# Heads split by parity over the partition halves in an attention block with a routed feed-forward

## The diff under test

The second scores are laid out anew: the halves of the partitions hold the even and the odd heads, and the columns hold, for each of the two batches, two heads of a row group. Each of the eight second-score matmuls and each of the eight subtractions of the maximum becomes two, of half the columns. The projection of the values writes even heads to one half of the partitions and odd heads to the other: four matmuls of 64x64 for each tile, where one of 128x128 was. For this `wv` is loaded as even and odd heads apart, by two DMAs. The weighted values then come out with channels in the partitions and the tokens of both batches in the columns, so that the output product is one matmul against `wox` (W_o and the nine columns for the gate's logits). The set-up of `swap`, `bmask`, `woc` and `wo4` is gone.

```diff
-            sp.dma_start(wv[:, :], W_v).then_inc(w_in, 16)
-            sp.dma_start(wo[:, :], W_o).then_inc(w_in, 16)
+            for p in range(2):
+                sp.dma_start(wv[:, p, :].rearrange("k (h d) -> k h d", d=DK),
+                             W_v.rearrange("k (h p d) -> p k h d", p=2, d=DK)[p]).then_inc(w_in, 16)
+            sp.dma_start(wox[:, 0:D], W_o).then_inc(w_in, 16)
...
+        def s2_of(o, t, b):
+            return sc[o, t, 256 + P * b:256 + P * b + P].rearrange("p (i q) -> p i q", q=S)
...
             def scores2(n):
                 c, u = n // CU, n % CU
-                for t in range(RT):
-                    for b in range(2):
-                        r, o = block_of(t, b)
-                        nc.tensor.matmul(sc[o, t, 256:512].rearrange("p (i q) -> p i q", i=HI), usel[r, u, :],
-                                         MD[c % 2][r, :, S * b:S * b + S], start=True, stop=False, skip_group_check=True)
-                for t in range(RT):
-                    for b in range(2):
-                        r, o = block_of(t, b)
-                        m = nc.tensor.matmul(sc[o, t, 256:512].rearrange("p (i q) -> p i q", i=HI),
-                                             kT[c % 3][r, tokens(n, b)], Qd[c % 3][r, :, tokens(n, b)],
-                                             start=False, stop=True, skip_group_check=True)
+                for b in range(2):
+                    for t in range(RT):
+                        for p in range(2):
+                            r, o = block_of(t, p)
+                            nc.tensor.matmul(s2_of(o, t, b), usel[r, u, :], MD[c % 2][r, p::2, S * b:S * b + S],
+                                             start=(b == 0), stop=False, skip_group_check=True)
+                for b in range(2):
+                    for t in range(RT):
+                        for p in range(2):
+                            r, o = block_of(t, p)
+                            m = nc.tensor.matmul(s2_of(o, t, b), kT[c % 3][r, tokens(n, b)], Qd[c % 3][r, p::2, tokens(n, b)],
+                                                 start=False, stop=True, skip_group_check=True)
                 m.then_inc(s2_ps, 1)
...
-                    for hh in range(2):
-                        for g in range(2):
+                    for i in range(2):
+                        for b in range(2):
                             for t in range(RT):
-                                h = HI * t + 2 * hh + g
-                                at = 32 * (H * u + h) - 16 * hh
-                                last = nc.tensor.matmul(pv[32 * t:32 * t + 32, S * g:S * g + S], vf[:, at:at + 32],
-                                                        PT[n % 2][:, h, :], start=False, stop=(hh == 1),
+                                at = 32 * (H * u + 8 * b + 2 * t + i) - 16 * i
+                                last = nc.tensor.matmul(pv[32 * t:32 * t + 32, S * b:S * b + S], vf[:, at:at + 32],
+                                                        PT[n % 2][:, HI * t + 2 * b + i, :], start=False, stop=(i == 1),
                                                         skip_group_check=True)
                 if 0 <= no < NU:
-                    for g in range(2):
-                        for t in range(RT):
-                            at = S * g + 32 * (t % 2)
-                            last = nc.tensor.matmul(pv[32 * t:32 * t + 32, 2 * P:2 * P + DX], OT[no % 2][:, at:at + 32],
-                                                    wo4[:, t // 2, g, :], start=(g == 0), stop=(g == 1), skip_group_check=True)
+                    last = nc.tensor.matmul(pv[:, 2 * P:2 * P + DX], OT[no % 2][:, :], wox[:, :], start=True, stop=True,
+                                            skip_group_check=True)
...
                     for u in range(CU):
-                        i = nc.tensor.matmul(m1[:, D * u:D * u + D], cT[:, P * u:P * u + P], wv[:, :], start=True, stop=True,
-                                             skip_group_check=True)
+                        for b in range(2):
+                            for p in range(2):
+                                i = nc.tensor.matmul(m1[S * p:S * p + S, D * u + S * b:D * u + S * b + S],
+                                                     cT[:, P * u + S * b:P * u + S * b + S], wv[:, p, :], start=True, stop=True,
+                                                     skip_group_check=True)
                     i.then_inc(v_ps, 1)
...
             def output_logits():
                 act.wait_ge(woc_ps, 1)
                 nc.scalar.activation(clog[:, :], pv[:, NX:2 * NX], ACT.Copy)
-                nc.scalar.activation(woc[:, :], pv[:, 0:NX], ACT.Copy).then_inc(woc_ok, 1)
+                nc.scalar.activation(wox[:, D:DX], pv[:, 0:NX], ACT.Copy).then_inc(wox_ok, 1)
...
-                    setup_wo()
+                    setup_turn()
                 if k == 6:
                     setup_gate_end()
-                if k == 7:
-                    setup_turn()
                 if k == 8:
                     setup_logits()
-                if k == 9:
-                    setup_logits_end()
```

More of the change, by code:

```diff
@@ L80, in gated_block @@
         ident = sb("ident", [P, P])
-        wq, wk, wv, wo = (sb(n, [P, D]) for n in ("wq", "wk", "wv", "wo"))
+        wq, wk = sb("wq", [P, D]), sb("wk", [P, D])
+        wv = sb("wv", [P, 2, S])
         wqp, wkp = sb("wqp", [P, D]), sb("wkp", [P, D])
@@ L88, in gated_block @@
         gx, tg, gf, tgf = (sb(n, [P, 1]) for n in ("gx", "tg", "gf", "tgf"))
-        wo4 = sb("wo4", [P, 2, 2, DX])
+        wox = sb("wox", [P, DX])
         wt = sb("wt", [P, 2, P])
-        woc, clog = sb("woc", [P, NX]), sb("clog", [P, NX])
-        swap = sb("swap", [P, P])
-        bmask = sb("bmask", [P, 2])
+        clog = sb("clog", [P, NX])
         kz = sb("kz", [P, 48])
@@ L188, in gated_block @@
         md_ok = sem("md_ok")
-        imask_ok, swap_ok, swap_ps, wo4_ok = (sem(n) for n in ("imask_ok", "swap_ok", "swap_ps", "wo4_ok"))
+        imask_ok = sem("imask_ok")
         s1_ps, mxa_ok, mx_ok, mT_ps, mS_ok, s2_ps, pt_ok = (sem(n) for n in ("s1_ps", "mxa_ok", "mx_ok", "mT_ps", "mS_ok", "s2_ps", "pt_ok"))
@@ L193, in gated_block @@
             sem(n) for n in ("gsq_ok", "gve_ok", "g_pay", "xw_ps", "xwT_ok", "xwt_ps", "lgx_ok"))
-        wt_ps, wt_ok, woc_ps, woc_ok, woc_sw, wox_ok, std_ok, peak_ok, lead_ok = (
-            sem(n) for n in ("wt_ps", "wt_ok", "woc_ps", "woc_ok", "woc_sw", "wox_ok", "std_ok", "peak_ok", "lead_ok"))
+        wt_ps, wt_ok, woc_ps, wox_ok, std_ok, peak_ok, lead_ok = (
+            sem(n) for n in ("wt_ps", "wt_ok", "woc_ps", "wox_ok", "std_ok", "peak_ok", "lead_ok"))
         diff_ok, ex_ok, oh_ok, cnt_ps, cnt_rd, pos_ok, gate_ok = (
@@ L203, in gated_block @@
             sem(n) for n in ("f_xn", "f_tr", "f_xT", "f_h", "f_g", "f_gtr", "f_gT", "f_o", "f_out"))
-        NQK, NWI, NWE = 4, 8, 1 + NE
+        NQK, NWI, NWE = 4, 9, 1 + NE
         def pv_turn(k):
@@ L524, in gate_weights_end @@
                 nc.scalar.activation(wc[:, 0:NE], m2[:, 0:NE], ACT.Copy).then_inc(wc_ok, 1)
-            def make_wo():
-                act.wait_ge(swap_ok, 1)
-                for b in range(2):
-                    nc.scalar.activation(wo4[:, b, b, 0:D], wo[:, :], ACT.Copy, scale=bmask[:, b:b + 1])
-            def make_wo_end():
-                act.wait_ge(swap_ps, 1)
-                for b in range(2):
-                    i = nc.scalar.activation(wo4[:, b, 1 - b, 0:D], pv[:, 0:D], ACT.Copy, scale=bmask[:, b:b + 1])
-                i.then_inc(wo4_ok, 1)
             def turned_weights():
@@ L619, in _ @@
                         act.wait_ge(pv_ps, pv_turn(CU * (s - 3) + CU - 1 + LAGV))
-                    for b in range(2):
-                        r = slice(S * b, S * b + S)
-                        i = nc.scalar.activation(V[s % 3][r, :, :, DK * b:DK * b + DK].rearrange("p u h d -> p (u h) d"),
+                    for p in range(2):
+                        r = slice(S * p, S * p + S)
+                        i = nc.scalar.activation(V[s % 3][r, :, :, DK * p:DK * p + DK].rearrange("p u h d -> p (u h) d"),
                                                  m1[r, :].rearrange("p (a d) -> p a d", d=DK), ACT.Copy)
@@ L637, in _ @@
                 if k == 6:
-                    make_wo()
-                    make_wo_end()
-                if k == 8:
                     turned_weights()
@@ L643, in _ @@
                     output_logits()
-                if k == 10:
-                    output_logits_end()
                 if k - LAGO - 1 >= 0:
@@ L759, in make_masks @@
                                       ).then_inc(sel_ok, 1)
[L761 to L769, removed]
             def gate_weights():
@@ L981, in _ @@
                     gate_weights()
-                    parities()
                 if 5 <= k < 5 + HI:
@@ L1060, in setup_out @@
                 pe.wait_ge(b16_ok, 1)
[L1061 to L1065, removed]
```

(11 more changed lines are left out.)

## What the kernel has to compute

```python
# B, S, D_MODEL = 128, 64, 128; NUM_HEADS, D_K = 16, 8
qh = split_heads(layernorm(x) @ W_q + b_q)
kh = split_heads(ctx @ W_k + b_k)
vh = split_heads(ctx @ W_v + b_v)
probs = softmax(einsum('bhqd,bhkd->bhqk', qh, kh) / sqrt(8))
a = einsum('bhqk,bhkd->bhqd', probs, vh).transpose(0, 2, 1, 3).reshape(B, S, 128)
x = x + tanh(g_xattn) * (a @ W_o + b_o)
z = layernorm(x)
gates = softmax((z @ w_red) @ normalized(wg).T)
e = argmax(gates)                       # one expert of 8 for each token
x = x + tanh(g_ffn) * max(gates) * (gelu(z @ W1[e] + b1[e]) @ W2[e] + b2[e])
```

## Where the time went without the edit

| | |
|---|---|
| time, median of 3 runs | 397.54 us (397.32 to 398.64) |
| profiled execution, own time | 396.49 us |
| its span | 394.7 us |
| granted TensorE clock, mean | 0.957 |
| TensorE matmul busy | 341.4 us, 86% |
| TensorE weight load busy | 254.4 us, 64% |
| VectorE busy | 303.7 us, 77% |
| GpSimd busy | 272.4 us, 69% |
| ScalarE busy | 237.5 us, 60% |

### One profiled run, no edit

How to read it: one execution, slowest core, us unless ns; L and a number is a source line. 1 busy time by engine, 2 the same in 40 slices (tenths; PEclk the granted TensorE clock), 3 DMA queues, 4 the chain that set the end, 5 groups by cost and what they waited for, 6 DMA issues and landing times. The chain is left out here.

```text
span 394.7 us, 18699 instructions
## 1 busy us (share of the span) xinstructions
PE 341.4 (86%) x7425; PEld 254.4 (64%) x7425; DVE 303.7 (77%) x887; ACT 237.5 (60%) x596; POOL 272.4 (69%) x349
## 2 busy tenths in 40 slices
PE   3767999889998999989998997867599999999960
PEld 2444567556676667667676675645478899999950
DVE  8873988667888988888988877896669888777740
ACT  3552677666776777777776786364564454545420
POOL 5456662652757789968987876757577777777772
PEclk9985899998999999999999999899999999999995
DMA  5156244142332242321321112101424444443210
GB/s 155 56 159 102 63 107 123 57 121 58 89 96 83 67 141 83 98 82 55 110 82 42 53 44 85 48 30 52 129 83 120 127 118 114 115 107 100 69 47 0
DMA packets 45234, 34.23 MB, mean 87 GB/s; under 512 B 7736, under 2 KB 41019, under 8 KB 45147
## 3 DMA queue, kind: packets, MB, share of 16 engines
q1 hardware_dynamic: 40504, 23.90, 22.2%
q0 software_dynamic: 4352, 9.00, 7.0%
q10 hardware_dynamic: 292, 0.13, 0.1%
HBM read 17.13 MB, written 10.04 MB: 69 GB/s over the span
## 5 line engine op out<-in xcount | busy, mean ns | idle before, releaser
L952 DVE TENSOR_REDUCE mx<-sc 128x8 f32<-128x512 f32 x128 | 82.2, 683 | 22.8 <-PE sc L1117 21.6
L469 POOL DMA_INDIRECT out<-fo,rr x71 | 70.4, 991 | 21.5 <-issue 11.5
L397 POOL DMA_INDIRECT records<-XR,pos x64 | 63.3, 989 | 21.8 <-issue 16.3
L958 DVE RECIPROCAL rec<-pv 128x128 f32<-128x128 f32 x64 | 61.1, 955 | 19.3 <-PE pv L1196 18.8
L582 ACT ACTIVATE PT<-sc 128x512 f32<-128x512 f32 x64 | 38.1, 596 | 35.5 <-issue 18.6
L1181 PE MATMUL pv<-PT,kz 128*32 128x128 f32 x1024 | 42.0, 279 | 8.0 <-DVE XR L964 6.7
L439 POOL TENSOR_TENSOR MD<-mS,imask 128x512 bf16<-128x512 bf16 x16 | 16.6, 1038 | 46.3 <-ACT mS L629 46.3
L1196 PE MATMUL pv<-wo,OT 128*32 128x137 f32 x1024 | 45.4, 284 | 2.0 <-issue 1.9
L1319 PE MATMUL m<-w,fgT 128*128 x284 | 47.2, 289 | 0.0
L372 POOL TENSOR_SCALAR xn<-XC,mv,rstd 128x128 f32<-128x128 f32 x56 | 43.8, 791 | 0.0
L1189 PE MATMUL pv<-PT,V 128*32 128x64 f32 x2048 | 41.7, 221 | 1.9 <-issue 1.9
(11 more groups left out here) (218 smaller groups left out, 753.0 us busy)
## 6 DMA issues: line engine op xcount, KB each, us to landing
rr<-records SPq DMA_DIRECT2D x71, 72.0 KB, 2.0
XC<-in_x SPq DMA_DIRECT2D x16, 256.0 KB, 4.4
C<-in_ctx SPq DMA_DIRECT2D x16, 256.0 KB
Qd<-Qf SPq DMA_DIRECT2D x64, 64.0 KB, 1.9
Kd<-kb SPq DMA_DIRECT2D x64, 32.0 KB
w<-in_L_ffn_W SPq DMA_DIRECT2D x16, 128.0 KB, 3.5
out<-fo,rr POOLq DMA_INDIRECT x71, 2.3
w1l<-in_L_ffn_W SPq DMA_DIRECT2D x8, 128.0 KB, 4.0
```

What stands on the lines that cost most here:

```text
L397: nc.gpsimd.indirect_dma_start(out=records, out_offset=bass.IndirectOffsetOnAxis(ap=pos[:, u:u + 1], axis=0), in_=XR[:, u, :], in_offset=N ...
L469: nc.gpsimd.indirect_dma_start(out=out_rows, out_offset=bass.IndirectOffsetOnAxis(ap=rr[q][:, R_ID:R_ID + 1].bitcast(U32), axis=0), in_=fo ...
L952: nc.vector.tensor_reduce(mx[c % 2][:, t:t + 2, HI * u:HI * u + HI], sc[:, t:t + 2, 0:256].rearrange("p t (i k) -> p t i k", i=HI), AX_X, ...
L958: nc.vector.reciprocal(rec[:, :], pv[:, P:2 * P]).then_inc(rec_ok, 1)
```

## Expected

TensorE was taken to set the pace, VectorE close behind: net about 0.1 us less per tile, 6 us over 64 tiles, 4.5 counted, with the start cancelling, gave 393 us, range 384 to 402.

## Measured

Run time went up by 3.5%.

The changed kernel took 413.56 us (median of ten, 408.3 to 417.36) against 398.21 us for the kernel before, run beside it: a ratio of 1.0348, 95% interval 1.030 to 1.0395. The forecast was 393 us.

What follows compares the result with a forecast made beforehand.

Steps and rivals of the forecast that it cites:

- The step that failed: While attention runs, TensorE sets the pace, busy 48.23 of 50 us; 0.1 us per tile is worth about 6 us.
- 48 narrow matmul instructions of the second scores: Second scores per tile: same columns, twice the instructions, about 0.67 us against 0.57; 0.05 to 0.1 us added.
- The output product: End of each tile: one 128x128x137 product, about 0.24 us, replaces 0.47 us; 0.23 us less per tile.
- The projection of the values: Values' projection, 1.16 us for four tiles: four times as many matmuls of half width and height; 0.05 us added per tile.
- the strongest way to end slower: Values' projection: half-width weight loads don't overlap, 1.16 becomes 2.1 us, 15 us in all, leaving about 402 us.
- The sum of all execution: TensorE's work per tile: net about 0.1 us less, 6 us over 64 tiles, of which 4.5 were counted.
- The start: Set-up before the tiles: about 1.5 us saved, against a copy that may wait 2 us more; taken to cancel.
- the mask set-up: At the start: the dropped mask work saves about the 1.5 us of waiting for woc.
- the weights in 32-byte pieces: At the start: value weights arrive in 32-byte pieces; the copy at 9.59 us may wait 2 us more.

## Looking back

### Why the prediction was wrong: the instructions were priced one by one, and their supply was not

The prediction was 393 us, a gain of 1.1%; the kernel took 413.56 us, a loss of 3.5% (ratio 1.0348, interval 1.030 to 1.0395).

**The main cause.** The changed kernel gives TensorE 245 instruction records (matmul passes, weight loads and semaphore waits) per tile of 128 tokens where 213 were, and they come in blocks of 256, one 16 KB packet of the instruction queue each. Four kernels with 229 to 261 records per tile all took 4.22 to 4.25 us for a block on average; single blocks of the changed kernel took 3.4 to 6.5 us. The kernel before used up a block in 4.54 us, and seldom waited; the changed one would use it up in less, and waits. At the first record of a block TensorE stood for 23.5 us in all between tile 8 and tile 60 of the 64, against 5.6 us. With only the second scores split in the kernel before, and the rest of the change left out, the time rose to 430.7 us, at 261 records per tile. With 16 records per tile taken out of the changed kernel, by one subtraction matmul of 256 columns instead of two of 128, it fell to 396.8 us. And with half of the query and key projections left out, 13 to 15 us less work of TensorE at the same number of records, the changed kernel still took 411 us while the kernel before gained 4.5 us.

**The step that failed.** The prediction let TensorE's execution alone set the pace, and gave the supply of its instructions no price. It said that 48 narrow matmul instructions of the second scores cost 0.67 us at a pace of 14 ns each, seen in a group of 32, and so 0.05 to 0.1 us more per tile. As execution the size was right, partly by luck: the second scores took 0.575 us instead of 0.565, far from 0.67, and the first scores behind them, which the change left alone, 0.271 instead of 0.221; together 0.06 us more. But a pace seen for half a microsecond is not one that can be held. With its weight loads that group of 32 ran at 7 ns a record. Over whole blocks TensorE got one record in 16.5 ns (4.22 us for 256), so 245 records need 4.04 us per tile, and 4.01 were measured, against 3.75 before. The trace of before held a hint, though not the limit itself: it had stalls of 1.8 and 1.9 us that ended for no reason but "issue", in the middle of groups of equal matmuls, and its 1440 matmuls and 1432 weight loads in the 50 us from 150 us on are one in 17.4 ns, 4% off the 16.7 ns that the changed kernel held for the same two kinds between tile 8 and tile 60.

The Trainium skill, in "Runtime: NRT & Kernel Launch", section "Instruction fetch mechanics", says that the sequencer refills instructions in 16 KiB blocks of 256 and that crossing a block is "mostly hidden". The trace agrees on the blocks (68 packets of 16 KB, stalls 256 records apart), and differs on the cost: 23.5 us of one 403.8 us span.

**The output product gained less than said.** The prediction read 0.47 us for the old product, took half of it, 0.24 us, for one 128x128x137 product, and so saved 0.23 us. The new product took 0.338 us, from its start to the next group's. And the 0.47 us were read where matmuls on 128x32 tiles follow, as in one tile of four; where a product on the whole array follows, the old one took 0.582 us, 0.11 us more. The new product needs the whole array itself, so this step now stands ahead of it: the group of value products became 0.11 us longer, 0.447 to 0.560 us. The two groups together went from 1.03 to 0.90 us, so 0.13 us are left of the 0.23. Some came back behind them: the query projection that can follow the product went from 1.056 to 0.951 us. The Trainium skill, in "TensorEngine Tiling (Array Packing)", section "Key Properties", says that a change of tiling mode drains TensorE. The 0.11 us of either kernel agree with that.

**The projection of the values cost nothing.** The prediction added 0.05 us per tile for its four times as many matmuls; four tiles took 1.088 us before and 1.082 us after: twice the columns in the same time, so the pairs of half-height matmuls overlap. What the prediction named as the strongest way to end slower, half-width weight loads that don't overlap and a projection of 2.1 us, did not happen. The sum of all execution, about 0.1 us less per tile, was as forecast, from other parts than it was added up from: the product's smaller gain was made up by this projection and by the shorter groups behind the product.

**The start was not a draw.** The prediction set 1.5 us saved at the mask set-up against 2 us lost to the weights in 32-byte pieces. The loss was there, a wait of 2.1 us on VectorE, but the first scores of tile 8 started 5.9 us earlier, 41.06 us instead of 46.98. In the profiled execution of before, TensorE's clock was at 1.2 GHz between 28 and 36 us, and at 2.4 GHz in the changed one. In two other executions, those with half the projections, both kernels ran that stretch at 1.2 GHz, and the changed one was still 3.4 us earlier (43.09 against 46.45). So by these rows some 3 us don't need the clock, and up to 2.5 us may be the clock's; no run took the two apart.

**What stays open.** Why a block comes late. Its packet took 0.9 to 1.9 us, and TensorE went on 1.34 us after its end, but the packet started anywhere from 0.05 to 3.9 us after the block before it had begun to execute. Other transfers may hold it up. In the changed kernel they kept the 16 DMA engines 43% busy, on average, ahead of the ten packets that started over 2 us after that point, and 24% ahead of the 31 that started within 1.5 us; in the kernel before it was 71% for four packets and 27% for 37. But one of the latest, at 3.4 us, had only 6% ahead of it, and no run changed the transfers. This scatter is a likely reason why executions of the changed kernel lie further apart (408.3 to 417.4 us) than those of the kernel before (396.1 to 402.5), but that is argued, not shown.

### What to carry to other kernels

Before work on TensorE is cut into more and narrower matmuls, count its records, matmul passes and weight loads, per microsecond: here, with semaphore waits counted too, the supply held about 61 per microsecond on average, and a kernel at 57 had no room for 15% more. A wait named "issue" in the middle of a group of equal matmuls, at a fixed distance in records, is the sign that instructions are late; here shorter matmuls then gained nothing (411 us with half of two projections left out), and one matmul with a wider access pattern in place of two gained more than its execution time says (396.8 us). Price such a change by columns and by records, and take the larger.

### What was new about the hardware

- TensorE's instructions arrive in blocks of 256 records, 16 KB, on a DMA queue of their own; a late block stopped TensorE for up to 2.6 us, and four kernels with 229 to 261 records per tile all ran at 4.22 to 4.25 us per block on average.
- Four 64x64 outputs with 128 rows, in pairs on either half of the columns, cost what one 128x128 product did (1.082 against 1.088 us for four tiles), in four times as many instructions.
- One matmul that writes its 256 columns in a permuted order, with three dimensions in the pattern, took the place of two at no cost that shows: its group lasts 0.133 us to the next start, against 0.136 us for the two.
